# Gates of the second expert network: sent to all partitions by DMA and applied with the rectification in one vector instruction

**Trace summary.** The page is one execution under the profiler, slowest core; times in us unless marked ns, Lnnn a source line. Parts: engine busy times, 40 slices in busy tenths (PEclk is TensorE's granted clock), DMA queues, the critical chain, the costliest instruction groups (busy, mean ns, idle before and its releaser), DMA issues.

```text
span 1371.5 us, 24816 instructions
## 1 busy us (share of the span) xinstructions
PE 1323.2 (96%) x6854; PEld 960.1 (70%) x6854; DVE 1067.3 (78%) x3649; ACT 871.0 (64%) x2152; POOL 289.6 (21%) x788
## 2 busy tenths in 40 slices
...
DMA packets 55187, 30.00 MB, mean 22 GB/s; under 512 B 3086, under 2 KB 54414, under 8 KB 55055
## 3 DMA queue, kind: packets, MB, share of 16 engines
...
...
## 4 chain that ended last, share of the span: by engine, by line
PE 93%; DVE 3%; ACT 2%; issue 1%; DMA 0%; POOL 0%; ACTq 0%; POOLq 0%; DVEq 0%
PE f_out L794 12%; PE bank L682 12%; PE bank L685 11%; PE bank L683 11%; PE f_out L682 5%; PE bank L644 4%; PE bank L593 4%; PE bank L714 4%; PE f_out L685 4%; PE f_out L683 4%; PE bank L765 3%; PE bank L631 2%; PE bank L742 2%; PE bank L702 2%; PE bank L666 2%; PE bank L578 2%
## 5 line engine op out<-in xcount | busy, mean ns | idle before, releaser
L1106 ACT ACTIVATE f_hi<-bank 128x512 fp32r<-128x512 f32 x256 | 150.9, 600 | 135.5 <-PE bank L685 134.7
L1478 DVE SCALAR_TENSOR_TENSOR f_lo<-bank,f_hi 128x512 fp32r<-128x512 f32 x256 | 171.6, 681 | 37.4 <-ACT f_hi L1106 36.4
L794 PE MATMUL f_out<-f_gated,w_full 128*128 128x512 f32 x384 | 184.6, 594 | 1.2 <-DVE f_gated L1505 1.2
L1505 DVE TENSOR_TENSOR f_gated<-f_relu,bank 128x512 f32<-128x512 f32 x192 | 126.5, 680 | 57.2 <-PE bank L765 26.1
L1136 ACT ACTIVATE f_relu<-bank,b_f 128x512 f32<-128x512 f32 x192 | 130.5, 687 | 61.0 <-PE bank L685 49.3
L1494 DVE SCALAR_TENSOR_TENSOR f_lo<-bank,f_hi 128x512 fp32r<-128x512 f32 x192 | 131.0, 684 | 30.2 <-ACT f_hi L1125 28.7
L682 PE MATMUL bank<-p_hi,w_f_hi 128*128 128x512 f32 x256 | 149.9, 586 | 0.0
L1125 ACT ACTIVATE f_hi<-bank 128x512 fp32r<-128x512 f32 x192 | 114.4, 599 | 55.3 <-PE bank L685 50.9
L682 PE MATMUL f_out<-f_hi,w_f_hi 128*128 128x512 f32 x256 | 116.7, 456 | 0.0
L794 PEld LDWEIGHTS f_out<-f_gated,w_full 128*128 128x128 f32 x384 | 70.1, 190 | 46.7 <-issue 34.0
L685 PE MATMUL f_out<-f_lo,w_f_hi 128*128 128x512 f32 x256 | 101.8, 398 | 0.1
(11 more groups left out here) (222 smaller groups left out, 3142.1 us busy)
## 6 DMA issues: line engine op xcount, KB each, us to landing
...
w_f_raw<-in_f_w SPq DMA_DIRECT2D x2, 512.0 KB, 5.4
...
```

Source lines behind the costliest of these rows:

```text
L794: M(f1_out[:, :], w3_full[:, columns(e)], turn(f1["gated"], n)[:, :], start=False, stop=e == E1 - 1).then_inc(f1["down_done"], 1)
L1106: S.activation(turn(f0["hi"], n)[:, :], bank_of["u", c, g][:, :], ACT.Relu)\
L1478: V.scalar_tensor_tensor(turn(f0["lo"], n)[:, :], bank_of["u", c, g][:, :], 0.0, turn(f0["hi"], n)[:, :].bitcast(F32), ALU.max, ALU.subtra ...
L1505: V.tensor_tensor(turn(f1["gated"], n)[:, :], turn(f1["relu2"], n)[:, :], bank_of["g", e, g][:, :], ALU.mult).then_inc(f1["gated_ready"], 1)
```

**Timings so far.**

| of the profiled execution | |
|---|---|
| its own time, span | 1373.6 us, 1371.5 us |
| TensorE matmul busy, instructions | 1323.2 us (96%), 6854 |
| VectorE busy | 1067.3 us (78%), 3649 |
| ScalarE busy | 871.0 us (64%), 2152 |
| GpSimd busy | 289.6 us (21%), 788 |
| mean granted TensorE clock | 0.986 |
| moved by DMA | 30.00 MB |
| gate matmuls, L765 | x192, 64.4 us busy |
| `mG`, L1505 | x192, 126.5 us busy, 680 ns each |
| `mR`, L1136 | x192, 130.5 us busy, 687 ns each |
| all TensorE matmul waits for `f_gated`, `q_spread` | 1.2 us, 0.8 us |

**Computes.**

```python
def _L1_ffn_ref(features, router_w1, router_b1, router_w2, router_b2,
                expert_w1, expert_b1, expert_w2, expert_b2, expert_w3, expert_b3):
    E, D, H, TOP_K = (6, 128, 128, 2)
    rh = relu(features @ router_w1 + router_b1)
    expert_logits = softmax(rh @ router_w2 + router_b2, axis=-1)
    top_w, top_i = top_k(expert_logits, TOP_K)
    routing_weights = softmax(top_w, axis=-1)
    h1 = relu(einsum('bsd,edh->bseh', features, expert_w1) + expert_b1)
    h2 = relu(einsum('bseh,ehf->bsef', h1, expert_w2) + expert_b2)
    expert_out = einsum('bsef,efo->bseo', h2, expert_w3) + expert_b3
    sel = take_along_axis(expert_out, top_i[:, :, :, None], axis=2)
    return sum(sel * routing_weights[..., None], axis=2)

x = x + _L0_gnn_ref(_layernorm(x), adj, ...)      # attention, letters a in the kernel
x = x + _L0_ffn_ref(_layernorm(x), ...)           # 32 small experts, p, u, d
x = x + _L1_gnn_ref(_layernorm(x), adj, ...)      # attention, b
x = x + _L1_ffn_ref(_layernorm(x), ...)           # the above, q, v, g, m, w
```

**Change tried.** The `g` matmuls, `mR`, `pick16` and the load of `gate_pick` are gone. Once per group TensorE turns the 24 columns of gates to rows (`qg`), ScalarE copies them to `gates_t` (`qC`), one DMA stores the 12,288 bytes in DRAM (`qd`), and another reads them back into all 128 partitions of one of two `gate_all` buffers (`qs`, 1.5 MB written). `mG` then takes `m`'s bank, applies max(m, -b2) and multiplies by the gate in one instruction. As relu(m + b2) = max(m, -b2) + b2, the missing part, b2 times W3, is computed once (`s_b2`) and added to b3, which was already multiplied by the gates. To make room, the raw weights of the setup lie in the `gate_all` buffers, and the first two `qs` wait until the setup has read them. The five order lists are written anew.

```diff
@@ tiles
-        pick16 = sb("pick16", [P, E1, P], BF16)
+        minus_b2 = sb("minus_b2", [P, E1])
...
+        GATES = GB * E1 * N
+        gate_all = sbs("gate_all", 2, [P, GATES])
+        gates_t = sb("gates_t", [GB * E1, N])
+        gates_dram = nc.dram_tensor("gates_dram", [2, GATES], F32, kind="Internal").ap()
...
@@ TensorE
-            def f1_gate(e):
-                def piece(g, b):
-                    bank = take(b, "g", e, g)
-                    if g == 0:
-                        pe.wait_ge(setup["pick"], 1)
-                    pe.wait_ge(p1["spread_ready"], g + 1)
-                    M(bank[:, :], pick16[:, e, :], turn(p1["spread"], g)[:, :], start=True, stop=True)\
-                        .then_inc(f1["gate_done"], 1)
-                    until(b, (f1["gated_ready"], nth(g, e, E1)))
-                return piece
+            def p1_gates(g, b):
+                bank = take(b, "q", "gates", g)
+                pe.wait_ge(p1["link"], nth(g, 19, p1["LINKS"]))
+                turn_back(bank[0:GB * E1, 0:N], p1["t6"]["gates"][:, :, :].rearrange("p b e -> p (b e)"), ident[:, :])\
+                    .then_inc(p1["gates_flipped"], 1)
+                until(b, (p1["gates_copied"], g + 1))
+
+            def s_b2(_, b):
...
+                for e in range(E1):
+                    last = M(bank[:, 0:D], b2_rows[:, e, :], w3_full[:, columns(e)], start=e == 0, stop=e == E1 - 1)
+                last.then_inc(setup["b2_moved"], 1)
...
@@ f1_mid
-                    until(b, (f1["relu2_ready"], n + 1))
+                    until(b, (f1["gated_ready"], n + 1))
@@ SyncE
+            def gates_store(g):
+                sp.wait_ge(p1["gates_copied"], g + 1)
+                again(sp, p1["gates_spread"], 16 * (g + 1) - 1, 32)
+                sp.dma_start(gates_dram[g % 2].rearrange("(r n) -> r n", n=N), gates_t[:, :])\
+                    .then_inc(p1["gates_stored"], 16)
+
+            def gates_spread(g):
+                sp.wait_ge(p1["gates_stored"], 16 * (g + 1))
...
+                again(sp, f1["gated_ready"], nth(g, E1 - 1, E1) - 1, 2 * E1)
+                sp.dma_start(turn(gate_all, g)[:, :], gates_dram[g % 2].partition_broadcast(P))\
+                    .then_inc(p1["gates_spread"], 16)
@@ ScalarE
-            def f1_relu2(e):
-                def piece(g):
-                    n = g * E1 + e
-                    act.wait_ge(f1["mid_done"], n + 1)
...
-                    S.activation(turn(f1["relu2"], n)[:, :], bank_of["m", e, g][:, :], ACT.Relu,
-                                 bias=b2_f1[:, e:e + 1]).then_inc(f1["relu2_ready"], 1)
-                return piece
+            def p1_gates(g):
+                act.wait_ge(p1["gates_flipped"], g + 1)
+                again(act, p1["gates_stored"], 16 * (g + 1) - 1, 16)
+                S.activation(gates_t[:, :], bank_of["q", "gates", g][0:GB * E1, 0:N], ACT.Copy)\
+                    .then_inc(p1["gates_copied"], 1)
@@ VectorE, f1_gated
-                    dve.wait_ge(f1["relu2_ready"], n + 1)
-                    dve.wait_ge(f1["gate_done"], n + 1)
+                    dve.wait_ge(f1["mid_done"], n + 1)
+                    dve.wait_ge(p1["gates_spread"], 16 * (g + 1))
...
                     again(dve, f1["down_done"], n, F1_BUFS)
-                    V.tensor_tensor(turn(f1["gated"], n)[:, :], turn(f1["relu2"], n)[:, :], bank_of["g", e, g][:, :],
-                                    ALU.mult).then_inc(f1["gated_ready"], 1)
+                    gates = turn(gate_all, g)[:, :].rearrange("p (b e n) -> p b e n", e=E1, n=N)[:, :, e, :]
+                    V.scalar_tensor_tensor(turn(f1["gated"], n)[:, :].rearrange("p (b n) -> p b n", n=N),
+                                           bank_of["m", e, g][:, :].rearrange("p (b n) -> p b n", n=N),
+                                           minus_b2[:, e:e + 1], gates, ALU.max, ALU.mult)\
+                        .then_inc(f1["gated_ready"], 1)
```

More of the change, by code:

```diff
@@ L30 @@
[L30 to L39, removed]
@@ new lines @@
+v3:3 v4:0 bf:2 bq:5 qt:2 pt:3 bm:5 bp:02 af:3 u0:5 aq:0 br:2 u1:3 am:0 bs:2 m2:5 v5:1 w0 w1 qf:4 w2 m3:0 m4:2
+qh:5 m5:3 w3 qr:1 w4 w5 v0:4 bq:0 wt:2 v1:5 as:3 bm:1 v2:0 ap:42 u2:3 u3:1 d0 u4:5 d1 u5:0 d2 d3 u6:3 u7:1 qg:2
+qf:4 m0:5 m1:2 v3:0 qh:3 v4:1 qt:4 d4 qr:3 pf:0 aq:4 ar:1 d5 pr:3 am:1 d6 d7 af:4 u0:0 dt:3 pt:1 u1:4 w0 bf:5
+m2:1 v5:3 bp:25 w1 w2 m3:0 m4:1 v0:4 br:3 m5:2 w3 bs:5 qg:0 w4 w5 v1:1 v2:3 wt:4 m0:2 m1:0 v3:5 v4:1 bq:4 qt:3
+d0 bm:5 as:4 ap:13 d1 u2:5 u3:4 w0 m2:2 v5:0 w1 w2 qf:5 m3:4 m4:1 ar:3 u4:2 m5:0 qh:4 w3 w4 qr:1 w5 v0:5 v1:3
@@ new lines @@
+wt:0 aq:4 u5:2 v2:1 am:5 d2 d3 u6:0 u7:4 pf:3 d4 d5 pr:2 d6 d7 af:1 u0:5 qg:0 dt:4 m0:3 m1:2 bf:1 v3:0 v4:4
+bp:15 d0 qt:0 pt:4 ap:15 br:0 u1:4 bs:0 as:1 u2:5 u3:0 ar:4 d1 u4:1 m2:3 v5:2 w0 w1 w2 m3:4 m4:5 u5:0 m5:3 bq:1
+w3 w4 bm:2 w5 aq:4 d2 d3 wt:5 am:1 u6:3 u7:0 pf:2 d4 d5 qf:4 pr:5 af:1 d6 d7 qh:2 v0:3 v1:0 dt:1 qr:4 pt:5 v2:2
+bf:3 ap:15 u0:0 bp:43 u1:2 u2:1 af:5 d0 u3:3 br:4 u4:0 bs:2 d1 as:5 ar:1 u5:4 d2 d3 u6:3 u7:2 pf:1 d4 d5 pr:0
+qg:5 m0:4 m1:3 v3:2 v4:5 bq:1 qt:0 d6 d7 bm:2 pt:1 u0:5 aq:0 dt:2 u1:1 am:0 bf:2 d0 u2:5 bp:01 m2:2 qf:4 v5:3 w0
@@ new lines @@
+qh:0 br:1 w1 qr:2 w2 bs:4 m3:3 m4:0 u3:1 m5:5 w3 w4 w5 v0:2 v1:4 wt:3 as:0 ap:51 d1 d2 d3 bq:3 v2:2 u4:4 qg:0
+bm:3 m0:1 m1:5 v3:0 v4:2 qt:3 aq:4 d4 ar:0 u5:3 am:4 u6:2 u7:0 qf:3 d5 pf:4 qh:3 d6 d7 qr:2 m2:3 dt:0 v5:1 w0
+bf:5 w1 w2 m3:4 bp:23 m4:0 m5:1 w3 br:5 w4 w5 bs:4 v0:2 v1:3 wt:0 pr:1 v2:5 as:4 af:2 u0:0 u1:3 ap:24 u2:5 u3:1
+qg:0 m0:3 d0 m1:5 v3:2 v4:4 qt:0 pt:1 d1 d2 d3 bq:2 ar:0 u4:4 bm:1 u5:2 u6:0 aq:1 d4 u7:4 pf:1 m2:2 v5:3 w0 w1
+qf:5 w2 m3:0 qh:4 m4:2 m5:3 qr:1 w3 w4 w5 v0:5 v1:0 wt:4 pr:2 v2:3 am:1 d5 d6 d7 qg:5 m0:4 m1:0 dt:2 v3:3 v4:1
@@ new lines @@
+bf:5 qt:2 pt:3 af:5 u0:2 u1:1 u2:3 d0 bp:52 u3:1 u4:3 ap:25 d1 br:1 m2:4 v5:0 bs:1 w0 w1 w2 m3:3 m4:2 as:5 ar:4
+m5:1 w3 bq:0 w4 w5 bm:3 u5:2 wt:5 d2 d3 aq:1 u6:4 u7:0 pf:3 am:5 d4 d5 qf:2 pr:1 d6 d7 af:4 qh:0 dt:3 v0:5 qr:2
+v1:1 bf:4 ap:03 v2:5 bp:42 u0:1 pt:2 u1:4 u2:0 u3:3 d0 br:5 u4:2 d1 bs:1 u5:4 as:0 ar:3 d2 d3 u6:5 u7:2 pf:1 d4
+d5 pr:3 qg:4 m0:0 m1:5 v3:2 v4:1 qt:4 d6 d7 af:3 bq:2 dt:4 bm:2 pt:1 bf:4 aq:3 u0:1 bp:42 am:3 d0 m2:1 v5:0 w0
+qf:5 br:3 w1 w2 qh:2 bs:4 m3:1 m4:0 qr:5 m5:3 w3 w4 w5 v0:2 v1:4 wt:1 as:0 ap:53 v2:2 u1:1 u2:4 u3:0 u4:2 d1
@@ new lines @@
+ar:1 u5:4 d2 qg:3 d3 m0:5 bq:0 m1:1 v3:2 bm:3 v4:4 qt:0 d4 u6:2 u7:3 pf:0 aq:4 d5 d6 d7 pr:2 am:3 dt:4 qf:0 m2:2
+v5:5 bf:1 w0 qh:3 bp:42 w1 qr:1 w2 br:0 m3:5 m4:3 bs:2 v0:4 m5:1 w3 w4 w5 v1:0 v2:5 wt:3 pt:2 as:1 af:4 u0:0
+u1:2 ap:34 u2:5 af:1 d0 u3:0 ar:2 bq:5 d1 qg:3 m0:4 bm:2 m1:5 v3:3 v4:0 qt:1 d2 d3 aq:2 u4:3 am:1 u5:0 u6:2 u7:3
+d4 qf:1 d5 pf:0 m2:4 qh:5 v5:1 w0 qr:5 w1 w2 m3:4 m4:0 v0:1 m5:2 w3 w4 w5 v1:3 v2:5 wt:4 pr:0 d6 d7 qg:2 m0:1
+m1:3 dt:4 v3:5 v4:0 bf:2 qt:4 pt:5 u0:2 bp:40 u1:5 d0 u2:2 br:0 u3:4 bs:5 u4:0 as:2 d1 u5:5 m2:4 v5:1 w0 w1 w2
@@ new lines @@
+m3:3 m4:0 ap:42 d2 d3 m5:1 bq:5 w3 w4 w5 bm:3 aq:0 wt:2 ar:4 u6:1 u7:5 pf:0 am:3 d4 pr:2 d5 d6 d7 qf:4 af:1 u0:5
+dt:0 ap:32 qh:1 bf:4 v0:0 qr:1 bp:45 v1:2 pt:3 v2:1 u1:0 u2:3 u3:4 d0 br:5 u4:2 d1 bs:1 u5:0 as:3 ar:4 d2 d3
+u6:5 u7:2 pf:1 d4 d5 pr:4 qg:0 m0:3 m1:5 v3:2 v4:1 qt:0 d6 d7 af:4 bq:2 dt:0 bm:2 pt:1 bf:0 aq:4 u0:1 bp:02 am:4
+d0 m2:1 v5:3 w0 qf:5 br:4 w1 w2 qh:0 bs:2 m3:1 m4:3 qr:5 m5:4 w3 w4 w5 v0:0 v1:2 wt:1 as:3 ap:54 v2:0 u1:1 u2:2
+u3:3 u4:0 d1 ar:1 u5:2 d2 qg:4 d3 m0:5 bq:3 m1:1 v3:0 bm:4 v4:2 qt:3 d4 u6:0 u7:4 pf:3 aq:2 d5 d6 d7 pr:0 am:4
@@ new lines @@
+dt:2 qf:3 m2:0 v5:5 bf:1 w0 qh:4 bp:20 w1 qr:1 w2 br:3 m3:5 m4:4 bs:0 v0:2 m5:1 w3 w4 w5 v1:3 v2:5 wt:4 pt:0
+as:1 af:2 u0:3 u1:0 ap:42 u2:5 af:1 d0 u3:3 ar:0 bq:5 d1 qg:2 m0:4 bm:0 m1:5 v3:2 v4:3 qt:1 d2 d3 aq:0 u4:2 am:1
+u5:3 u6:0 u7:2 d4 qf:1 d5 pf:3 m2:4 qh:5 v5:1 w0 qr:5 w1 w2 m3:4 m4:3 v0:1 m5:0 w3 w4 w5 v1:2 v2:5 wt:4 pr:3 d6
+d7 qg:0 m0:1 m1:2 dt:4 v3:5 v4:3 bf:0 qt:4 pt:5 u0:0 bp:43 u1:5 d0 u2:0 br:3 u3:4 bs:5 u4:3 as:0 d1 u5:5 m2:4
+v5:1 w0 w1 w2 m3:2 m4:3 ap:40 d2 d3 m5:1 bq:5 w3 w4 w5 bm:2 aq:3 wt:0 ar:4 u6:1 u7:5 pf:3 am:2 d4 pr:0 d5 d6 d7
@@ new lines @@
+qf:4 af:1 u0:5 dt:3 ap:20 qh:1 bf:4 v0:3 qr:1 bp:45 v1:0 pt:2 v2:1 u1:3 u2:2 u3:4 d0 br:5 u4:0 d1 bs:1 u5:3 as:2
+ar:4 d2 d3 u6:5 u7:0 pf:1 d4 d5 pr:4 qg:3 m0:2 m1:5 v3:0 v4:1 qt:3 d6 d7 af:4 bq:0 dt:3 bm:0 pt:1 bf:3 aq:4 u0:1
+bp:30 am:4 d0 m2:1 v5:2 w0 qf:5 br:4 w1 w2 qh:0 bs:3 m3:1 m4:2 qr:5 m5:4 w3 w4 w5 v0:0 v1:3 wt:1 as:2 ap:54 v2:0
+u1:1 u2:3 u3:2 u4:0 d1 ar:1 u5:3 d2 qg:4 d3 m0:5 bq:2 m1:1 v3:0 bm:4 v4:3 qt:2 d4 u6:0 u7:4 pf:2 aq:3 d5 d6 d7
+pr:0 am:4 dt:3 qf:2 m2:0 v5:5 bf:1 w0 qh:4 bp:30 w1 qr:1 w2 br:2 m3:5 m4:4 bs:0 v0:3 m5:1 w3 w4 w5 v1:2 v2:5
@@ new lines @@
+wt:4 pt:0 as:1 af:3 u0:2 u1:0 ap:43 u2:5 af:1 d0 u3:2 ar:0 bq:5 d1 qg:3 m0:4 bm:0 m1:5 v3:3 v4:2 qt:1 d2 d3 aq:0
+u4:3 am:1 u5:2 u6:0 u7:3 d4 qf:1 d5 pf:2 m2:4 qh:5 v5:1 w0 qr:5 w1 w2 m3:4 m4:2 v0:1 m5:0 w3 w4 w5 v1:3 v2:5
+wt:4 pr:2 d6 d7 qg:0 m0:1 m1:3 dt:4 v3:5 v4:2 bf:0 qt:4 pt:5 u0:0 bp:42 u1:5 d0 u2:0 br:2 u3:4 bs:5 u4:2 as:0 d1
```

(77 more changed lines are left out.)

349 lines of the change are left out of this document (124 added, 225 removed).

**Outcome.** Run time went down by 2.4%.

The changed kernel takes 1340.17 us (median of 4 runs, 1338.33 to 1340.71), the kernel before 1372.12 us beside it: a ratio of 0.9763, with a 95% interval of 0.9746 to 0.978, or 32 us less. The forecast was 1337 us, 1321 to 1365.

A forecast was written before the change was run, and what follows sets the result against it. The prediction took TensorE to bound the kernel, busy 397.9 of 400 us in the steady part. From 1371.6 us it took 42.8 for gate matmuls and added 4 for transpositions and 4 for end idling: 1337 us, range 1321 to 1365.

The forecast's parts named there:

- The price of a gate matmul: TensorE: each gate matmul takes its slot of 0.223 us, not its recorded 0.38 us; 192 of them are 42.8 us.
- ScalarE's relief: ScalarE, 66% busy in the steady part: removing its 130.5 us of rectification is worth almost nothing, as TensorE bounds.
- The vector instruction at the same price: VectorE: the instruction taking over the rectification costs about what the present multiplication costs, 0.68 us.
- The longer way of the gates, in time: Transposition, copy, store (about 2 us) and read (7 to 13 us) arrive about in time, beside some 13 us of TensorE work.
- The term for the end: Last groups: less other work fills the wait for the gates; 4 us added to TensorE's 16 us of idle time.
- The strongest case for the other side: Every group's read lands 3 us late, VectorE stops, TensorE lacks banks: 96 us lost, about 1425 us; chance of slower 0.13.

**Why the prediction was right.**

**The main cause.** The kernel became 32 us faster (1372.1 to 1340.2 us, ratio 0.9763) because 192 gate matmuls left TensorE, which is busy 99% of the steady part. With 192 matmuls of the same size put back into the changed kernel, on data that nobody waits for, it took 1379.2 us, 39.0 more; with the gate matmuls merely shortened in the kernel before, and nothing else touched, that kernel fell from 1373.1 to 1350.1 us.

**The price of a gate matmul.** The prediction took not the recorded 0.38 us but the distance from start to start, 0.223 us, so 42.8 us for 192, less 3.5 for 32 transpositions: 39 us. TensorE's busy time fell by 38.7 us. This was the step that carried the sum, and it held: 192 such matmuls put back into the changed kernel raised its busy time by 44.6 us and its time by 39.0, 0.232 and 0.203 us each. The recorded durations would have given 192 x 0.38 = 73 us. That 38.7 meets 39 to the third of a microsecond is luck: the trace of the changed kernel lacks 88 matmul records, and the change brings 12 matmuls more in the setup and a lower mean clock (0.979 against 0.986), for which the sum had no term. The Trainium skill, "TensorE: Matmul & The Clock Gate", section "Step-by-step: what each phase is for", has one column go in per cycle, which at 2.4 GHz makes an estimate of 0.213 us for 512 columns; the trace shows 0.223.

**ScalarE's relief.** It was said to be worth almost nothing, and in the kernel before so it is: with the rectification of the kernel before cut to an eighth of its columns, which takes 67 us off ScalarE, the kernel stayed at 1371.3 us (ratio 0.9999, 0.9988 to 1.0009). The reverse does not hold: with a ScalarE instruction of the same size put behind each rounding of the first layer, the changed kernel took 1353.0 us, 12.8 more. Taking work from an engine with room gave nothing; putting work into its in-order list cost, and TensorE's waits for it grew. Whether it is the place or the amount was not separated. So the relief brings no gain by itself, but the changed kernel's lists may need a part of it to keep the gain; no run separates the two.

**The vector instruction at the same price.** It was forecast at 0.68 us and takes 0.744, 12 us more over 192. VectorE is 84% busy in the steady part with it, and TensorE's idle time there went only from 2.1 to 3.1 us in 400.

**The longer way of the gates, in time.** The forecast had the read in 7 to 13 us, the store in about 2, some 13 us of TensorE work laid beside them, and so the gates about in time. The read takes 6.2 us (6.1 to 8.3), less than was said; the store, from its issue to the read's, 1.3 to 3.4 us; the laid-out work is 12.7 us in the group looked at. The first use comes 9.8 us after the read's issue in the median group, 3.3 us behind its landing. With store and read left out from the third group on, the kernel gained 6.6 us, all of it in the last two groups: up to the thirtieth the two kernels keep step. The term for the end was 4 us of idle time. TensorE's idle time behind 1200 us grew by about that, from 15.9 to 19.2 us, but its mean clock there also fell, from 0.97 to 0.92, and that had no term: in the last group VectorE waited 3.8 us for the transfer, TensorE 5.7 us for VectorE, and TensorE's next matmuls ran at half clock. That fits the 3 us between 1337 forecast and 1340.2 measured, but so would the setup's matmuls, and the two profiled spans lie 35.1 us apart, as far as the forecast's sum had it; where the 3 us lie is not shown.

**The strongest case for the other side.** The prediction said that a read 3 us later than the lists allow would cost about 3 us in every group. (Its 1425 us for this is 1429 by its own numbers, 1371.6 - 39 + 96.) It did not happen, but the mechanism is real: with each group's read done twice, the first use came 3.5 us later in the median group and the kernel took 1454.6 us, 3.6 us more for each of the 32 groups. The change is safe by some 3 us of laid-out work in the median group, and by 1 us in the tightest of the first 31, not by its nature.
